# A fused token, attention and mixture-of-experts layer: the expert tiles run two deep over two sets of PSUM banks, and the last tiles are listed in another order

## The chip, the cores and the metric

The kernel runs on one core of one Trainium2 chip. The core has five engines that run their own instruction streams: TensorE (PE, matmuls; PEld are its weight loads), VectorE (DVE), ScalarE (ACT), GpSimd (POOL) and SyncE (SP). SP mostly issues DMAs. Engines wait for each other on semaphores. The metric is device time in microseconds (us).

## The reference

`reference` has three layers. 32 images are cut into 64 patches each and embedded by a gated, noisy linear layer; with 128 text rows per image this gives 32 x 192 = 6144 tokens of 128 features. Then comes attention with 8 heads over each image. Last comes the part that this change touches:

```
logits = xf @ router_w
gate_vals, idx = jax.lax.top_k(logits, 2)
gates = softmax(gate_vals)
for e in range(8):
    h = relu(xf @ w1[e] + b1[e]) @ w2[e] + b2[e]          # 128 -> 512 -> 128
    y = layernorm(xf + h, gamma[e], beta[e])
    out += where(idx == e, gates, 0) * y
```

Everything is in float32. The kernel computes an expert only for the tokens that chose it, so 12288 rows go through an expert.

## The kernel before

The front part works on 16 pairs of images. It ends by scattering each token's row twice into `sorted_d` (HBM), grouped by expert. The expert part then walks over `GRID` = 56 tiles: 47 full tiles of 256 rows (`chunks(g)` = 2) and after them 9 half tiles of 128 rows, for what is left over of each expert. A table `plan`, computed on DVE from the counts, holds for each tile its first row in `sorted_d` and its expert. The first 28 tiles (`EARLY`) are planned when 12 pairs are through (`plan_early`); the rest is planned during tiles 5 to 10, and the halves last.

One tile `g` goes through these stages. Each has its own semaphore.

- SP `load(g)` (L444) brings the rows into `xs[g % 6]` (the buffers xn). It waits until tile g-6 has been read (`b_z`, `b_dest`). `load_weights(g)` (L457) brings one expert's 706.5 KB (w1, w2, biases, layernorm vectors) into `ws[g % 6]`. It waits for `b_y` of tile g-6. SP issues in the fixed order load(g), load_weights(g), load(g+1), ..., so load(g) stands behind the wait of load_weights(g-1), which is for `b_y` of tile g-7.
- PE turns the rows (L874, bank mbk 0), ACT copies them to `xsT` (L616), PE multiplies by w1 (L884, "up", banks sbk 0 and 1), ACT applies relu (L622, `hid`), PE multiplies by w2 (L896, "down", banks avb and mbk 1 in turn).
- DVE adds the residual (L1355, `z`), takes mean and variance (L1368, L1374), and one tile later scales (L1332, then L1362, `y`). ACT gives the square root (L628).
- POOL scatters the rows of y to `expert_d` in token order (L1570).

PE's order is a software pipeline: step t of the loop at L958 issues turn(t+1), up(t), down(t-1). DVE's order is `step_b(old, fin)` with fin = old - 1: the z of tile `old`, then the y of the tile before it. ACT's step t is copy(t+1), relu(t), root(t-2).

After the last tile SP waits for all scatters (L484) and brings the two results of each token back in pieces (L490, `PIECES`). ACT weighs one result (L671) and DVE sums both and the residual, pair by pair (L1453, L1458). SP and ACT store. The buffers for what comes back (`y1`, `y2`) lie over the weight buffers: pairs 0 to 7 over `stk` (ws 0 to 3), pairs 12 to 15 over `pexs` (ws 4 and 5).

Of the kernel before, what the change touches and what calls it, by code (L numbers as in the profile page):

```python
# [7 lines left out]
ALU = mybir.AluOpType  # L8
# [8 lines left out]
P = 128  # L17
# [31 lines left out]
ROOT = 4  # L49
FAR = 1.0e6  # L50
# [5 lines left out]
PIECES = ((0, 1), (1, 1), (2, 2), (4, 2), (6, 2), (8, 4), (12, 4))  # L56

EARLY, EARLY_PAIRS = 28, 12
assert EARLY * G <= 2 * COLS * EARLY_PAIRS - NE * (G - 1)

# [13 lines left out]
def chunks(g):  # L74

    return 2 if g < FULL else 1
# [54 lines left out]
def early_fusion(nc, a, out):  # L131
    ctx = ExitStack()
    with ctx:
# [121 lines left out]
        cnt = sb("cnt", [P, NE])  # L255
        cnti = sb("cnti", [P, NE], I32)
        cntt = sb("cntt", [P, 2, NE], I32)
        ntl = sb("ntl", [P, 2, NE])
# [15 lines left out]
        shift = sb("shift", [P, NE + 1])  # L274
        apart = sb("apart", [P, NE])
        step8 = sb("step8", [P, NE])
        cum = sb("cum", [P, NE])
        past = sb("past", [P, SLOTS, NE])
        pastn = sb("pastn", [P, SLOTS, NE])
# [20 lines left out]
        hid = [room(1024 * i, (FC, G)) for i in range(2)]  # L300
        xsT = [room(2048 + 256 * i, (G,)) for i in range(2)]
# [18 lines left out]
        y1 = [group_of(stk32, 0), group_of(stk32, 3072), group_of(vxf, 0), group_of(flat0, 0)]  # L320
        y2 = [group_of(stk32, 1536), group_of(stk32, 4608), group_of(vxf, 1536), group_of(flat0, 1536)]
# [48 lines left out]
        def _(sp):  # L370
# [65 lines left out]
            def load(g):  # L436
                row = sp.value_load(plan[0:1, 0, g:g + 1], min_val=0, max_val=NE * CAP)
                if g < 6:

                    after(sp, d_sum, EARLY_PAIRS - 6 + g)  # L440
                after(sp, b_z, g - 6)
                after(sp, b_dest, g - 6)
                n = chunks(g)
                sp.dma_start(xs[g % 6][:, 0:n, :], sorted_d[bass.ds(row, n * P), :].rearrange("(c p) d -> p c d", c=n)  # L444
                             ).then_inc(xs_in[g % 6], 16)

            def load_weights(g):
                e = sp.value_load(plan[0:1, 1, g:g + 1], min_val=0, max_val=NE - 1)
# [19 lines left out]
            for g in range(6, GRID):  # L468
                if g == EARLY:
                    sp.wait_ge(plan_made, 2)  # L470
# [4 lines left out]
                if g == FULL:  # L475
                    sp.wait_ge(plan_made, 3)
# [10 lines left out]
            for i, (q, n) in enumerate(PIECES):  # L487
# [4 lines left out]
            for q in range(0, PAIRS, 2):  # L492
# [3 lines left out]
                for s in range(2):  # L496
# [3 lines left out]
                    if q < LATE:  # L500
                        sp.dma_start(out[2 * q + s:2 * q + 4:2, 0:PAT, :].rearrange("q p d -> p q d"),
                                     o[PAT * s:PAT * (s + 1), at + 1:at + 2 * TILES:TILES, :]).then_inc(c_out, 16)
            sp.wait_ge(c_out, 16 * 4 * (PAIRS // 2))

        @block.scalar
        def _(act):
# [103 lines left out]

            def step_b(nxt, cur):
                if 0 <= nxt < GRID:
                    act.wait_ge(b_xt, nxt + 1)
                    after(act, b_up, nxt - 2, 2)
                    n = chunks(nxt) * P
                    act.activation(xsT[nxt % 2][:, 0:n], bank[6][:, 0:n], ACT.Copy).then_inc(b_xs, 1)  # L616
                if 0 <= cur < GRID:
                    after(act, b_dn, cur - 2)
                    n = chunks(cur) * P
                    for c in range(FC):  # L620
                        act.wait_ge(b_up, cur * 2 + c // 2 + 1)
                        act.activation(hid[cur % 2][:, c, 0:n], bank[4 + c // 2][:, (c % 2) * G:(c % 2) * G + n],  # L622
                                       ACT.Relu, bias=ws[cur % 6][:, AT_B1 + c:AT_B1 + c + 1]).then_inc(b_hid, 1)
                if ROOT <= cur - 2 < GRID:
                    old = cur - 2
                    act.wait_ge(b_mv, old + 1)
                    after(act, b_rs, old - 2)
                    act.activation(sd4[old % 2][:, 0:chunks(old)], mv4[old % 2][:, 0:chunks(old), 1], ACT.Sqrt, bias=epsf[:, 0:1]).then_inc(b_sd, 1)  # L628
# [35 lines left out]
            for t in range(5, GRID + 2):  # L664
                step_b(t + 1, t)

            for q in range(PAIRS):
# [4 lines left out]
                ins.then_inc(c_first, 1)  # L672
            for q in range(LATE, PAIRS, 2):
# [8 lines left out]
        def _(pe):  # L682
# [183 lines left out]

            def step_b(nxt, cur, old):
                if 0 <= nxt < GRID:
                    after_dma(pe, xs_in, nxt)
                    if nxt == 0:  # L870
                        after(pe, d_cn, PAIRS - 1)
                    after(pe, b_xs, nxt - 1)
                    for k in range(chunks(nxt)):
                        last = pe.transpose(bank[6][:, k * P:(k + 1) * P], xs[nxt % 6][:, k, 0:D], ident[:, :])  # L874
                    last.then_inc(b_xt, 1)
                if 0 <= cur < GRID:
                    after_dma(pe, ws_in, cur)
                    pe.wait_ge(b_xs, cur + 1)
                    if cur == 0:
                        after(pe, a_pex, PAIRS - 1, MERGED)  # L880
                    n = chunks(cur) * P
                    for c in range(FC):
                        after(pe, b_hid, cur - 1, FC, c + 2 - c % 2)
                        last = pe.matmul(bank[4 + c // 2][:, (c % 2) * G:(c % 2) * G + n],  # L884
                                         ws[cur % 6][:, c * P:(c + 1) * P], xsT[cur % 2][:, 0:n], start=True, stop=True)
                        if c % 2:
                            last.then_inc(b_up, 1)
                if 0 <= old < GRID:
                    if old == 0:
                        after(pe, a_cx, PAIRS - 1, 2)  # L890
                    after(pe, b_z, old - 2)
                    pe.wait_ge(b_hid, old * FC + FC)
                    for k in range(chunks(old)):
                        ok = bank[3 + 4 * (old % 2)][:, k * D:(k + 1) * D]
                        for c in range(FC):
                            last = pe.matmul(ok, hid[old % 2][:, c, k * P:(k + 1) * P],  # L896
                                             ws[old % 6][:, F + c * D:F + (c + 1) * D], start=(c == 0), stop=(c == FC - 1))
                    last.then_inc(b_dn, 1)
# [59 lines left out]
            for t in range(6, GRID + 1):  # L958
                step_b(t + 1, t, t - 1)

        @block.vector
        def _(dve):
# [238 lines left out]
            def plan_early():  # L1201
# [3 lines left out]
                dve.tensor_tensor(cnt[:, :], base[EARLY_PAIRS % 2][:, :], ecap[:, :], ALU.subtract).then_inc(plan_step, 1)  # L1205
                dve.wait_ge(plan_step, 1)
                dve.tensor_copy(cnti[:, :], cnt[:, :]).then_inc(plan_step, 1)
# [433 lines left out]
```

## Time and profile before

| | us |
|---|---|
| median of 3 runs (lowest, highest) | 580.95 (577.95, 589.26) |
| the profiled execution | 582.01 |
| its span in the trace | 580.3 |
| granted TensorE clock, mean over the span | 0.903 |

The span is 1.7 us shorter than the execution's time. Times in rows are counted from the span's start. A timeline row merges like instructions that follow each other: start, length, engine, line, operation, output<-input, count, and in brackets the idle time before it and who ended it. Engines ending in q (SPq, POOLq) are the sequencers, which issue DMAs.

### The profile page before, as it was taken

Reading aid. Unit: us, or ns where it says so; the run is one execution under the profiler, and the core shown is the slowest. Engines: PE = TensorE matmul, PEld = TensorE weight load, DVE = VectorE, ACT = ScalarE, POOL = GpSimd, SP = SyncE. Lnnn points to the kernel's source line nnn. Section 1 sums busy time; section 2 is a strip of 40 time slices with the busy share of each in tenths; the row PEclk is TensorE's granted clock in tenths of the full one; section 3 lists DMA queues with packets and bytes.
Section 4 is the critical chain, followed back from the end, with each engine's and each line's share of the span. In section 5 each row is a group of like instructions: output and inputs, shape, how many; then the busy total and the mean of one; then the engine's idle time right before and its main releaser. Section 6 shows DMA issues by size and latency. Waiting matters only on the chain. (4 is left out here: it accounts for less than half of the span.)

```text
span 580.3 us, 15124 instructions
## 1 busy us (share of the span) xinstructions
PE 463.9 (80%) x4392; PEld 360.8 (62%) x4392; DVE 443.8 (76%) x1760; ACT 342.5 (59%) x791; POOL 310.6 (54%) x446
## 2 busy tenths in 40 slices
PE   3677777886968988879898869899999999997300
PEld 3454444564644665556455559899999999997300
DVE  5864866897857588878777738999878888888577
ACT  4465455766856567667666434666555565656263
POOL 2441021357783176576765866766775555555300
PEclk9787888998998699889889879999999999999855
DMA  5156736437186232133311564888999889879198
GB/s 164 47 161 193 182 92 153 110 92 164 57 217 141 59 101 73 52 102 111 113 41 36 174 236 132 247 270 259 295 324 295 264 268 260 263 255 329 48 380 242
DMA packets 74211, 101.56 MB, mean 175 GB/s; under 512 B 10654, under 2 KB 58177, under 8 KB 74130
## 3 DMA queue, kind: packets, MB, share of 16 engines
q1 hardware_dynamic: 53250, 77.61, 45.5%
q0 software_dynamic: 6416, 12.93, 6.5%
q10 hardware_dynamic: 14464, 10.06, 5.9%
q8 instruction: 36, 0.59, 0.4%
q14 instruction: 45, 0.37, 0.2%
HBM read 74.40 MB, written 32.38 MB: 184 GB/s over the span
## 5 line engine op out<-in xcount | busy, mean ns | idle before, releaser
L1570 POOL DMA_INDIRECT expert_d<-pexs,dest x103 | 106.2, 1031 | 66.6 <-DVE pexs L1362 45.5
L1076 DVE TENSOR_REDUCE mx<-mbk 128x4 f32<-128x768 f32 x96 | 91.3, 951 | 41.4 <-PE mbk L762 40.8
L1556 POOL DMA_INDIRECT sorted_d<-pay,slot x96 | 96.5, 1005 | 39.1 <-issue 26.0
L581 ACT ACTIVATE pexs<-sbk 128x768 f32<-128x768 f32 x96 | 77.5, 807 | 26.5 <-PE sbk L789 25.1
L622 ACT ACTIVATE pexs<-sbk,stk 128x256 f32<-128x256 f32 (+1 forms) x152 | 59.0, 455 | 17.2 <-PE sbk L884 16.9
L884 PE MATMUL sbk<-pexs,stk 128*128 128x256 f32 (+1 forms) x304 | 68.8, 371 | 0.0
L884 PEld LDWEIGHTS sbk<-pexs,stk 128*128 128x128 f32 x304 | 53.1, 194 | 5.5
L762 PE MATMUL mbk<-stk 48*64 48x192 f16 (+1 forms) x512 | 35.6, 265 | 19.6 <-DVE mx L1076 13.1
L789 PE MATMUL sbk<-stk 49*64 49x192 f16 (+1 forms) x512 | 35.7, 268 | 16.5 <-ACT pexs L581 10.2
L1519 POOL TENSOR_TENSOR kept<-h,lnb 128x384 f32<-128x384 f32 x16 | 16.0, 1001 | 53.3 <-DVE h L1051 53.2
L616 ACT ACTIVATE pexs<-mbk 128x256 f32<-128x256 f32 (+1 forms) x56 | 20.3, 363 | 36.1 <-PE mbk L874 35.6
L804 PE MATMUL avb<-pexs,vxs 128*32 128x192 f32 x512 | 39.1, 381 | 1.4 <-issue 0.9
L762 PEld LDWEIGHTS mbk<-stk 48*64 48x64 f16 (+1 forms) x512 | 13.7, 103 | 42.5 <-issue 34.4
L807 PE MATMUL avb<-pexs,vxs 128*32 128x192 f32 x512 | 38.4, 375 | 0.0
L896 PEld LDWEIGHTS avb<-stk,pexs 128*128 128x128 f32 x280 | 34.6, 194 | 1.0
L789 PEld LDWEIGHTS sbk<-stk 49*64 49x64 f16 (+1 forms) x512 | 14.4, 104 | 33.2 <-issue 31.1
L896 PE MATMUL avb<-stk,pexs 128*128 128x128 f32 x280 | 34.7, 277 | 0.0
L896 PEld LDWEIGHTS mbk<-stk,pexs 128*128 128x128 f32 x280 | 34.0, 192 | 1.0 <-issue 0.2
L896 PE MATMUL mbk<-stk,pexs 128*128 128x128 f32 x280 | 34.4, 275 | 0.0
L622 ACT ACTIVATE pexs<-sbk,pexs 128x256 f32<-128x256 f32 (+1 forms) x72 | 28.0, 454 | 7.9 <-PE sbk L884 7.7
L884 PE MATMUL sbk<-pexs 128*128 128x256 f32 (+1 forms) x144 | 31.6, 362 | 0.0
L729 PE MATMUL sbk<-xT,wqkv 128*128 128x384 f32 x64 | 28.3, 571 | 3.5 <-ACT xT L542 3.5
(237 smaller groups left out, 1105.6 us busy)
## 6 DMA issues: line engine op xcount, KB each, us to landing
stk<-pack_d SPq DMA_DIRECT2D x38, 706.5 KB
pexs<-pack_d SPq DMA_DIRECT2D x18, 706.5 KB
stack_d<-kq ACTq DMA_DIRECT2D x48, 192.0 KB, 2.9
stk<-stack_d SPq DMA_DIRECT2D x64, 144.0 KB, 3.2
xn<-sorted_d SPq DMA_DIRECT2D x47, 132.0 KB
pack_d<-in_w SPq DMA_DIRECT2D x16, 256.0 KB
stk<-expert_d SPq DMA_DIRECT2D x6, 384.0 KB, 6.0
xin<-in_xp SPq DMA_DIRECT2D x16, 128.0 KB, 5.2
```

Of the source, the lines that this page charges most:

```text
L581: act.activation(pex[p % 2][m][:, :, :], sbk[:, :, 0:COLS], ACT.Exp, scale=0.25).then_inc(a_pex, 1)
L622: act.activation(hid[cur % 2][:, c, 0:n], bank[4 + c // 2][:, (c % 2) * G:(c % 2) * G + n], ACT.Relu, bias=ws[cur % 6][:, AT_B1 + c:AT_B1 ...
L729: last = pe.matmul(sbk[:, i, 0:COLS], wqkv[:, 1 - i, :], xT[p % 2][:, :], start=True, stop=True)
L762: last = pe.matmul(dst, queries, keys, start=True, stop=True)
L789: last = pe.matmul(dst, keys, queries, start=True, stop=True)
L804: pe.matmul(dst, v[:, 1 + b, head, :], e[3 * g + 2 * pair][:, half, b * SEQ:(b + 1) * SEQ], start=True, stop=False)
L807: last = pe.matmul(dst, v[:, 3 * b, head, :], e[3 * g + 1][:, half, pair * SEQ:(pair + 1) * SEQ], start=False, stop=True)
L884: last = pe.matmul(bank[4 + c // 2][:, (c % 2) * G:(c % 2) * G + n], ws[cur % 6][:, c * P:(c + 1) * P], xsT[cur % 2][:, 0:n], start=True, ...
L896: last = pe.matmul(ok, hid[old % 2][:, c, k * P:(k + 1) * P], ws[old % 6][:, F + c * D:F + (c + 1) * D], start=(c == 0), stop=(c == FC - 1))
L1076: dve.tensor_reduce(dst, mbk[:, :, 0:COLS].rearrange("p h (c s) -> p h c s", c=2), AX.X, ALU.max).then_inc(d_mx, 1)
L1556: pool.indirect_dma_start(sorted_d[:, :], bass.IndirectOffsetOnAxis(ap=slot[p % 6][:, 2 * k + w:2 * k + w + 1], axis=0), pay[p % 6][:, k, ...
L1570: pool.indirect_dma_start(expert_d[:, :], bass.IndirectOffsetOnAxis(ap=dest[fin % 6][:, k:k + 1], axis=0), ye[fin % 4][:, k, :], None, bou ...
```

## The change

- **Two sets of banks.** From tile `DEEP` = 10 on, odd tiles turn their rows into gen 2 and put the up product into gen 0 and gen 1, which the front part no longer uses; even tiles keep mbk 0 and sbk. `xsT` and `hid` get a third buffer each.
- **A deeper lag.** From step 10 on PE's step t is turn(t+2), up(t), down(t-2). ACT follows: copy(t+2), relu(t), root(t-3). DVE's and SP's orders for the tiles are the same as before, as are the six buffers of rows and of weights and what their loads wait for.
- **The list of tiles.** `TILE` gives each place in the walk its size and its slot in the plan: 28 full ones, then 15 full and 9 halves mixed, then 4 full ones (`TAIL`). The plan splits each expert's late tiles in two parts, so that the four last tiles hold no token of the first 12 pairs. This makes `plan_counts` to `plan_rows` longer by some ten small DVE instructions and doubles the width of some.
- **The end.** When tile 51 (`CLOSED` = 52 tiles) has been scattered, SP brings back the pieces of pairs 0 to 11, while the four last tiles are still under way; `y1` and `y2` lie elsewhere for that (a new buffer `spare` takes one group). DVE sums pair 0 ahead of its last but one tile step and pair 1 ahead of its last. Pairs 12 to 15 are brought back after the last scatter.

```diff
+DEEP = 10
-PIECES = ((0, 1), (1, 1), (2, 2), (4, 2), (6, 2), (8, 4), (12, 4))
+PIECES = ((0, 1), (1, 1), (2, 2), (4, 2), (6, 2), (8, 2), (10, 2), (12, 1), (13, 1), (14, 2))
...
+def tile_order():
+    mixed, fulls, halves = [], 0, 0
+    for i in range(OPEN):
+        mixed.append((2, EARLY + i))
+        while (halves + 1) * OPEN <= (i + 1) * HALF:
+            mixed.append((1, FULL + halves))
+            halves += 1
+    return [(2, g) for g in range(EARLY)] + mixed + [(2, FULL - TAIL + i) for i in range(TAIL)]
...
+        def turn_bank(g):
+            return bank[2 if g >= DEEP and g % 2 else 6]
+        def up_bank(g, c):
+            return bank[(0 if g >= DEEP and g % 2 else 4) + c // 2][:, (c % 2) * G:(c % 2) * G + chunks(g) * P]
 ...
-            for i in range(4):
-                last = GRID - 1 - (GRID - 1 - i) % 4
-                sp.wait_ge(ye_out[i], 16 * blocks_to(last, chunks(last) - 1, 4))
+            scattered_below(CLOSED)
+            for i in range(EARLY_PIECES):
+                rows_back(i)
+            store(0)
+            store(2)
+            scattered_below(GRID)
+            for i in range(EARLY_PIECES, len(PIECES)):
+                rows_back(i)
+            for q in range(4, PAIRS, 2):
+                store(q)
 ...
-            for t in range(6, GRID + 1):
+            for t in range(6, DEEP):
                 step_b(t + 1, t, t - 1)
+            turn_rows(DEEP + 1)
+            for t in range(DEEP, GRID + 2):
+                if t + 2 < GRID:
+                    turn_rows(t + 2)
+                if t < GRID:
+                    up(t)
+                if t > DEEP:
+                    down(t - 2)
 ...
-            for t in range(12, GRID + 2):
-                step_b(t - 1, t - 2)
+            for t in range(13, GRID):
+                step_b(t - 1, t - 2)
+            sums(0); step_b(GRID - 1, GRID - 2); sums(1); step_b(-1, GRID - 1)
+            for q in range(2, PAIRS):
+                sums(q)
```

How this moves instructions is best seen on TensorE from step 9 on. Tile 10 has its rows in xn0, tile 11 in xn1, tiles 12 to 15 in xn6 to xn9. Before, steps 9 to 11 stand like this:

```order
L874 MATMUL mbk<-ident,xn0 128x128 x2
L884 MATMUL sbk<-pexs1,stk 128x256 x4
L896 MATMUL avb<-stk,pexs1 128x128 x8
L874 MATMUL mbk<-ident,xn1 128x128 x2
L884 MATMUL sbk<-pexs1,pexs0 128x256 x4
L896 MATMUL mbk<-stk,pexs1 128x128 x8
L874 MATMUL mbk<-ident,xn6 128x128 x2
L884 MATMUL sbk<-pexs1,pexs0 128x256 x4
L896 MATMUL avb<-pexs0,pexs1 128x128 x8
```

After the change the same place in TensorE's stream, steps 9 to 11 and the start of 12, reads:

```order
L952 MATMUL mbk<-ident,xn0 128x128 x2
L962 MATMUL sbk<-pexs1,stk 128x256 x4
L975 MATMUL avb<-stk,pexs0 128x128 x8
L952 MATMUL gen2<-ident,xn1 128x128 x2
L952 MATMUL mbk<-ident,xn6 128x128 x2
L962 MATMUL sbk<-pexs1,pexs0 128x256 x4
L952 MATMUL gen2<-ident,xn7 128x128 x2
L962 MATMUL gen0<-pexs0 128x256 x2
L962 MATMUL gen1<-pexs0 128x256 x2
L975 MATMUL mbk<-stk,pexs1 128x128 x8
L952 MATMUL mbk<-ident,xn8 128x128 x2
```

The rows of tile 12 (xn6) are now turned ahead of the up product of tile 10, one step sooner than before, and the down product of tile 9 has moved behind the up product of tile 11, one step later.

The other place is the end of VectorE's tile work. Before, the last half tile's z (first row) and y (L1362) are followed at once by all sums:

```order
L1355 TENSOR_TENSOR pexs1<-mbk,pexs1 128x128
L1362 SCALAR_TENSOR_TENSOR pexs1<-pexs1,rs4_0,stk 128x128
L1368 BN_STATS stat4<-pexs1 128x6
L1374 BN_AGGR mv4_1<-stat4 128x2
L1332 SCALAR_TENSOR_TENSOR pexs1<-pexs1,mv4_1,stk 128x128
L1351 RECIPROCAL rs4_1<-sd4_1 128x1
L1362 SCALAR_TENSOR_TENSOR pexs1<-pexs1,rs4_1,stk 128x128
L1453 SCALAR_TENSOR_TENSOR stk<-stk,kept0 128x128 x3
```

Now the sum of pair 0 stands ahead of the step with the z of tile 55 (L1466), and that of pair 1 ahead of the last y (the last row):

```order
L1561 SCALAR_TENSOR_TENSOR stk<-stk,kept0 128x128 x3
L1566 TENSOR_TENSOR stk<-stk,kept0 128x384
L1443 SCALAR_TENSOR_TENSOR pexs1<-pexs1,mv4_0,stk 128x128 x2
L1450 TENSOR_SCALAR first<-xn7,stk 128x2
L1454 SCALAR_TENSOR_TENSOR dest1<-first,xn7 128x2
L1457 TENSOR_TENSOR pexs1<-xn7,stk 128x256
L1462 RECIPROCAL rs4_0<-sd4_0 128x2
L1466 TENSOR_TENSOR pexs1<-mbk,pexs1 128x256
L1473 SCALAR_TENSOR_TENSOR pexs1<-pexs1,rs4_0,stk 128x128 x2
L1479 BN_STATS stat4<-pexs1 128x6 x2
L1485 BN_AGGR mv4_1<-stat4 128x2 x2
L1561 SCALAR_TENSOR_TENSOR stk<-stk,kept1 128x128 x3
```

The tiles at the end are full ones (128x256), and two of the sixteen sums have moved in between them.

## Rows read from the trace of the kernel before

**Rows 1.** The page: busy tenths in 40 slices of 14.5 us, PE and DMA.
```profile
PE   3677777886968988879898869899999999997300
DMA  5156736437186232133311564888999889879198
```
**Rows 2.** Windows by stage: length, busy time of PE, PEld, DVE, ACT, POOL (instructions), granted clock, DMA share, GB/s.
```profile
380.30:518.70 138.40, 138.08 (x962) 130.32 (x962) 119.19 (x512) 81.77 (x223) 86.83 (x85) 1.00 0.88 275
518.70:542.10 23.40, 20.21 (x171) 19.17 (x170) 20.05 (x96) 14.10 (x53) 12.75 (x13) 1.00 0.73 257
```
**Rows 3.** Timeline of full steps 42 to 44.
```profile
504.04 0.38 PE L874 MATMUL mbk<-ident,xn 128*128 128x128 f32 x2
504.31 0.42 DVE L1355 TENSOR_TENSOR pexs<-mbk,pexs 128x256 f32<-128x256 f32 x1 [0.35 <-PE mbk L896]
504.65 0.61 DVE L1362 SCALAR_TENSOR_TENSOR pexs<-pexs,rs 128x128 f32<-128x128 f32 x2
505.47 0.34 SPq L457 DMA_DIRECT2D pexs<-pack_d  x1
506.61 0.34 SPq L444 DMA_DIRECT2D xn<-sorted_d  x1
507.77 0.38 PE L874 MATMUL mbk<-ident,xn 128*128 128x128 f32 x2
```
**Rows 4.** DMA issues between 504 and 508 us.
```profile
xn<-sorted_d SPq DMA_DIRECT2D x1, 66.0 KB
```
**Rows 5.** Timeline: the first half tile's rows are turned, one block (x1).
```profile
515.24 0.27 PE L874 MATMUL mbk<-ident,xn 128*128 128x128 f32 x1
```
**Rows 6.** Windows of 0.4 us, columns as in rows 2: the DMAs of that load.
```profile
506.00:506.40 0.40, 0.40 (x5) 0.40 (x4) 0.40 (x2) 0.40 (x2) 0.37 (x1) 1.00 0.20 62
...
508.00:508.40 0.40, 0.40 (x4) 0.38 (x3) 0.36 (x2) 0.21 (x1) 0.40 (x1) 1.00 1.06 410
...
509.20:509.60 0.40, 0.40 (x4) 0.35 (x3) 0.37 (x3) 0.40 (x2) 0.00 (x0) 1.00 0.77 275
509.60:510.00 0.40, 0.40 (x5) 0.37 (x4) 0.36 (x3) 0.40 (x2) 0.24 (x1) 1.00 0.09 28
```
**Rows 7.** Chain of waits among the half tiles: one load of rows, start, length.
```profile
529.97 4.82 DMA xn<-sorted_d
```
**Rows 8.** Timeline among the half tiles: a turn that waited for its rows.
```profile
532.25 0.33 PE L874 MATMUL mbk<-ident,xn 128*128 128x128 f32 x1 [1.66 <-DMA xn<-sorted_d]
```
**Rows 9.** The page, DMA issues: size, median us to landing.
```profile
stk<-stack_d SPq DMA_DIRECT2D x64, 144.0 KB, 3.2
```
**Rows 10.** DMA issues from 520 us on: the shortest landing.
```profile
out<-pexs SPq DMA_DIRECT2D x4, 128.0 KB, 2.4
```
**Rows 11.** Timeline near step 11, while DVE still works on the plan.
```profile
383.97 0.35 SPq L457 DMA_DIRECT2D stk<-pack_d  x1
384.06 0.38 PE L874 MATMUL mbk<-ident,xn 128*128 128x128 f32 x2
386.46 0.42 DVE L1355 TENSOR_TENSOR pexs<-mbk,pexs 128x256 f32<-128x256 f32 x1
387.62 0.35 SPq L457 DMA_DIRECT2D stk<-pack_d  x1
```
**Rows 12.** Chain of waits at the end: from the last y on.
```profile
544.65 0.36 DVE pexs L1362
...
545.21 0.97 POOL expert_d L1570
...
546.48 2.11 DMA expert_d<-pexs,dest
...
548.68 0.33 SPq L490
...
558.75 0.80 DVE stk L1453 x3
...
560.13 0.80 DVE stk L1453 x3
...
576.13 0.56 DVE pexs L1458
```
**Rows 13.** Timeline at the end: ACT's first weighing.
```profile
551.67 0.98 ACT L671 ACTIVATE stk<-stk,kept 128x128 f32<-128x128 f32 x3 [7.25 <-DMA stk<-expert_d]
```
**Rows 14.** Windows of 10 us, columns as in rows 2: clock beside PE's gaps.
```profile
280.00:290.00 10.00, 7.59 (x93) 4.45 (x95) 6.59 (x22) 6.45 (x11) 7.82 (x12) 0.83 0.51 147
530.00:540.00 10.00, 7.89 (x67) 7.39 (x66) 7.81 (x39) 5.97 (x23) 4.39 (x5) 1.00 0.75 274
```

More of the change, by code:

```diff
@@ L436, in load @@
             def load(g):
-                row = sp.value_load(plan[0:1, 0, g:g + 1], min_val=0, max_val=NE * CAP)
+                row = sp.value_load(plan[0:1, 0, slot_of(g):slot_of(g) + 1], min_val=0, max_val=NE * CAP)
                 if g < 6:
@@ L491, in _, with store @@
                                  ).then_inc(c_in[i], 16)
-            for q in range(0, PAIRS, 2):
+            def store(q):
                 sp.wait_ge(c_sum, q + 2)
@@ L609, in gate_exp, with rows_turned @@
                 act.activation(gex[p % 2][:, :], gap[p % 2][:, :], ACT.Exp).then_inc(a_gex, 1)
-            def step_b(nxt, cur):
[L612 to L628, printed above, removed]
+            def rows_turned(g):
+                act.wait_ge(b_xt, g + 1)
+                after(act, b_up, g - 3, 2)
+                n = chunks(g) * P
+                act.activation(xsT[g % 3][:, 0:n], turn_bank(g)[:, 0:n], ACT.Copy).then_inc(b_xs, 1)
@@ new lines, in hidden, with root @@
+            def hidden(g):
+                after(act, b_dn, g - 3)
+                n = chunks(g) * P
+                for c in range(FC):
+                    act.wait_ge(b_up, g * 2 + c // 2 + 1)
+                    act.activation(hid[g % 3][:, c, 0:n], up_bank(g, c), ACT.Relu,
+                                   bias=ws[g % 6][:, AT_B1 + c:AT_B1 + c + 1]).then_inc(b_hid, 1)
+            def root(g):
+                if ROOT <= g < GRID:
+                    act.wait_ge(b_mv, g + 1)
+                    after(act, b_rs, g - 2)
+                    act.activation(sd4[g % 2][:, 0:chunks(g)], mv4[g % 2][:, 0:chunks(g), 1], ACT.Sqrt, bias=epsf[:, 0:1]).then_inc(b_sd, 1)
@@ L865, in count @@
                 last.then_inc(pe_rank, 1)
-            def step_b(nxt, cur, old):
[L868 to L898, printed above, removed]
@@ new lines, in turn_rows, with up @@
+            def turn_rows(g):
+                after_dma(pe, xs_in, g)
+                if g == 0:
+                    after(pe, d_cn, PAIRS - 1)
+                after(pe, b_xs, turned_before(g))
+                for k in range(chunks(g)):
+                    last = pe.transpose(turn_bank(g)[:, k * P:(k + 1) * P], xs[g % 6][:, k, 0:D], ident[:, :])
+                last.then_inc(b_xt, 1)
+            def up(g):
+                after_dma(pe, ws_in, g)
+                pe.wait_ge(b_xs, g + 1)
+                if g == 0:
+                    after(pe, a_pex, PAIRS - 1, MERGED)
+                for c in range(FC):
+                    after(pe, b_hid, up_before(g), FC, c + 2 - c % 2)
+                    last = pe.matmul(up_bank(g, c), ws[g % 6][:, c * P:(c + 1) * P], xsT[g % 3][:, 0:chunks(g) * P],
+                                     start=True, stop=True)
+                    if c % 2:
+                        last.then_inc(b_up, 1)
@@ new lines, in down @@
+            def down(g):
+                if g == 0:
+                    after(pe, a_cx, PAIRS - 1, 2)
+                after(pe, b_z, g - 2)
+                pe.wait_ge(b_hid, g * FC + FC)
+                for k in range(chunks(g)):
+                    ok = bank[3 + 4 * (g % 2)][:, k * D:(k + 1) * D]
+                    for c in range(FC):
+                        last = pe.matmul(ok, hid[g % 3][:, c, k * P:(k + 1) * P],
+                                         ws[g % 6][:, F + c * D:F + (c + 1) * D], start=(c == 0), stop=(c == FC - 1))
+                last.then_inc(b_dn, 1)
@@ L900, in _ @@
+            def step_b(nxt, cur, old):
+                turn_rows(nxt)
+                if cur >= 0:
+                    up(cur)
+                if old >= 0:
+                    down(old)
             tokens(0); tokens(1); turn_biases(); embed(0); tokens(2); embed(1); tokens(3); embed(2); turn_x(0)
@@ L1240, in _ @@
             full = ntl[:, 1, :]
+            both_parts = parts[:, :, :].rearrange("p a e -> p (a e)")
             def plan_counts():
@@ L1254, in plan_counts @@
                 dve.wait_ge(plan_step, 15)
[L1255 to L1266 removed]
+                dve.tensor_tensor(parts[:, 0, :], ntl[:, 2, :], full, ALU.min).then_inc(plan_step, 1)
```

164 lines of the change are left out of this document (109 added, 55 removed).

## The prediction

> **What bounds the kernel now.** I read the page's slices first. From about 370 us on PE's row is all nines until it falls off at about 540 us [rows 1]: the expert tiles are PE's. The windows by stage say how tightly. From step 10 (380.3 us) to the first half tile (518.7 us), PE works 138.08 of 138.40 us at the full clock, and DMA 0.88 of the time [rows 2]. That is 37 full tiles in 138.4 us, 3.73 us each. Among the nine half tiles PE idles 3.2 us of 23.4 us [rows 2], and the timeline shows for what: a turn waits 1.66 us for its rows [rows 8], which were 4.82 us under way [rows 7]. The last y ends at 545.0 us, the scatter has landed at 548.6 us, ACT weighs from 551.67 us on, and then DVE sums one pair every 1.38 us (558.75 to 560.13 us) up to 576.7 us; the last stores take the 3.6 us to the span's end [rows 12, 13]. So there are two limits in a row: PE up to 542.1 us, then 38.2 us of tail.
>
> Both parts of the change aim at waits. The bank sets and the deeper lag can only remove waits of PE inside the tiles, and among the full ones there are 0.3 us of these in 138.4 us [rows 2]. They gain nothing there. The question is what they cost.
>
> **The lag and the prefetch.** The loads of rows are tied to the finished tiles: load(g) leaves SP after y of tile g-7, and DVE computes that y just behind z of tile g-6, which waits for down(g-6). In the timeline of step 43 (PE starts it at 504.04 us) z comes at 504.31, y ends at 505.26, the weights leave at 505.47 and the rows at 506.61 us [rows 3]. That row load is of tile 47: it moves 66 KB, half of a full tile's [rows 4], and PE turns tile 47, the first with one block, at 515.24 us, three steps later [rows 5]. So rows leave 2.57 us after the end of the down they hang on, and PE wants them 8.6 us after that.
>
> After the change down(41) is issued one step later and turn(47) one step sooner. Between the end of the step that holds down(g-6) and the start of the step that turns g there were three steps; now there is one. At an unchanged pace the rows would leave 3.73 - 2.57 = 1.16 us ahead of the turn. The six buffers and their waits were not changed.
>
> How long do the rows take? Behind the pair of issues of 505.47 and 506.61 us, DMA is nearly idle at 506.0 us, runs at up to 410 GB/s, and falls to 28 GB/s at 509.6 us [rows 6]. Rows stand behind the weights in the same queue, so they land at about 509.6 us, 3.0 us after their issue; 144 KB elsewhere take 3.2 us [rows 9]. Bounds: 2.4 us, the shortest landing of a like size [rows 10], and 4.82 us in the crowded halves [rows 7]. I take 3.0. The turn then starts 2.57 + 3.0 = 5.6 us after the end of that down.
>
> The loop that this makes spans two steps: start(s) >= end of step s-2 + 5.6. So two steps take at least 3.73 + 5.6 = 9.33 us, 4.66 us each instead of 3.73. PE waits 0.93 us a step on average; it may come as one wait of 1.9 us every second step. Weights lose one step of their lead too, but keep two (7.46 us from a point 1.43 us into the first), enough for the roughly 3.7 us in which their transfer is over (505.47 to at most 509.2 us).
>
> The Trainium skill speaks against the change here (DMA: Bandwidth & Descriptors, Anatomy of one DMA): a DMA has about 2.0 us of fixed cost, most of it the write receipt, beside bytes over 436 GB/s. By that alone a lead of 1.16 us can't cover a load, of whatever size. Our rows are stricter, since the load also queues behind 706.5 KB of weights. The page's price for a lone load is a rival below.
>
> **The sum for the tiles.** Step 10 holds no down and two turns, so the deeper order fills its pipe first. DVE is late here, because it still computes the plan: z is at 386.46 and the weights leave at 387.62 us, 3.6 instead of 1.43 us behind the step's start at 384.06 [rows 11]. Steps 10 and 11 are short or still fed, and step 12 starts at about 388.5 (before: 387.8). With 1.5 us more for the late DVE (bounds 0 and 4; the plan is also some ten small instructions longer) I count from 390. From step 12 to step 54 there are 21 double steps: 21 x 9.33 = 195.9 us. Three of the even tiles are halves, each 1.84 us shorter on PE: -5.5. Where z, y or rows are of a half the loop is shorter by a few tenths: -2.6 in all. Step 54 starts at 577.8, step 55 at 581.5 us, and its up and the three downs left (four times 1.85 us) end at 588.9 us. Before, the last down ended at 542.1: **+46.8 us**. The 3.2 us of waits among the halves are gone in this, since no stretch has halves alone any more.
>
> **The sum for the tail.** Tile 51's y comes 1.3 us into step 55; its scatter needs 0.97 + 0.3 + 2.1 us [rows 12], and pair 0 is with ACT about 3.0 us behind SP's issue (548.68 to 551.67 us) and weighed 1 us later [rows 12, 13]: 8.9 us into step 55. DVE reaches that sum at about 7.6, so it waits 1.3 us, sums (1.4), does the full step of tile 55 (3.3), sums pair 1 (1.4) and does the last y (1.5): the last y ends 16.5 us into step 55, at 598.0 us. Behind it stand 14 sums instead of 16, with all their data there: the 4.7 MB of 12 pairs need some 12 us of DMA at 400 GB/s, and pairs 12 to 15 leave SP 3.7 us after the last y and are wanted 13.8 us after it. 14 x 1.38 = 19.3, and 3.6 for the stores: the span ends at 620.9 us. Before, 35.3 us lay between last y and end, now 22.9; but the last y now lies 9.1 instead of 2.9 us behind the last down, since the tiles are full and two sums stand between them. Net **-6.2 us**.
>
> 580.3 + 46.8 - 6.2 = 620.9 us of span. With the 1.7 us around the span of the profiled execution this is 622.6; the median of the runs lies 1.1 us under the profiled execution. I say **622 us**, 7% slower.
>
> **Rivals.**
> - *The rows land sooner,* since DMA has less to do per us. With 2.4 us [rows 10] a double step takes 8.7 us: 21 x 0.6 = 13 us less, 609 us. For it: the queue is emptier. Against it: it was already empty when the weights of rows 6 began. The skill's fixed cost and 132 KB over 436 GB/s would give the same 609 us. Chance 0.18.
> - *PE's gaps cost its clock.* In the front part a window with PE 7.6 of 10 us busy has 0.83 of the clock; among the halves one with 7.9 of 10 us has 1.00 [rows 14]. PE will be busy some 80%. If the granted clock is 0.9 on average, a step's work is 4.14 us and a double step 0.4 us longer: 9 us more, 631 us. The skill (TensorE: Matmul & The Clock Gate, HAM oscillation) tells of a kernel in which DMA waits between matmuls bring the throttle back at each tile; at half the clock throughout PE alone would need 7.5 us a step, which no row here suggests. Chance 0.17.
> - *The other side: the rows come in time.* If load(g) were released a step sooner than I read it, PE would stay dense. Then the tiles end at 542.1 - 3.2 = 538.9, the last y at 548.0, the span at 570.9 us, and a run takes 572 us, 1.5% faster. It is decided by one number: rows must land within 1.16 us of their issue, or leave 1.9 us sooner. Against it: the shortest landing is 2.4 us. Chance 0.06.
> - *Nothing in the tiles moves, and the tail gains nothing either,* because DVE waits for pair 0 and holds the last tiles: about 580 us. It needs the same failure of the argument. Chance 0.02.
> - The forecast itself, double steps of 9.1 to 9.6 us: chance 0.57.
>
> **The numbers.** 622 us. Low end: the early landing with no loss from the plan, 603. High end: the clock's cost on top of landings of 3.5 us, 642. That leaves out some 0.18. A change of 2% is about what a measurement of this kernel can tell. Slower by over 2% holds all cases but the last two rivals and what is unforeseen: 0.92. Same 0.05, faster 0.03.
>
> **What would show it.** Right: from 390 us on PE busy 75 to 85% where it was 100%; waits of PE's turn for xn<-sorted_d in about every second step, some 1.9 us each and some 40 us in all; SP's issue of rows within about 3 us ahead of the turn that uses them; DMA share down to about 0.7. In the tail: the first expert_d loads issued some 5 us into the last up step, the last y followed by 14 sums without a gap, some 23 us before the end. Wrong: full steps still 3.73 us apart would fell the argument on the lead; waits of PE's up for weights would mean that the weights were mis-sized; a granted clock under 0.95 from 390 to 580 us would speak for the second rival; a gap among the sums would mean that the early loads came late.

## The result, and the profile after

The changed kernel takes 662.23 us (median of 10 runs, 656.68 to 670.04); beside it, on the same chip, the kernel before took 584.47 us (10 runs, 577.95 to 589.55). The ratio is **1.134, interval 1.128 to 1.140**: slower by 13%, where 7% was forecast. 662 us is outside the range of 603 to 642.

| | before | after | forecast |
|---|---|---|---|
| time of a run, us | 584.47 | 662.23 | 622 |
| span of the profiled execution, us | 580.3 | 660.4 | 620.9 |
| PE busy, us | 463.9 | 489.4 | |
| end of the last down, us | 542.1 | 628.8 | 588.9 |
| end of the last y, us | 545.0 | 636.9 | 598.0 |

The page of the kernel after, busy tenths of PE, its granted clock and DMA in 40 slices of 16.5 us, set against [rows 1]:

```profile
PE   4687778889788888889678967777686767585900
PEclk9969779989789997889879989998988788887965
DMA  5265564464713212421565855665646455645398
```

The row of nines is gone: from slice 23 (380 us) on PE is busy six to eight tenths, DMA four to seven where it was eight or nine, and the clock drops below nine tenths in several slices. Windows of the tiles' stretch, with the columns of [rows 2]:

```profile
390.00:440.00 50.00, 36.86 (x244) 33.32 (x243) 33.37 (x148) 20.56 (x56) 25.36 (x25) 1.00 0.63 198
440.00:500.00 60.00, 43.37 (x277) 39.41 (x275) 35.54 (x145) 22.92 (x65) 25.13 (x24) 0.94 0.58 185
500.00:560.00 60.00, 44.29 (x252) 39.90 (x253) 26.78 (x117) 22.09 (x66) 16.55 (x18) 0.83 0.53 171
560.00:610.00 50.00, 33.53 (x201) 30.01 (x200) 26.05 (x114) 17.65 (x54) 15.73 (x17) 0.86 0.54 170
```

PE works 158.0 of 220 us, 72%, and part of that at a clock of 0.83 to 0.94. What PE waits for, from its waits between 380 and 610 us (waited for; us in total, times, longest):

```profile
PE mbk L952 <- DMA xn<-sorted_d: 50.7, 20, 4.3
PE gen L952 <- DMA xn<-sorted_d: 14.8, 9, 2.6
```

Nothing else is listed for PE's matmuls: 65.5 us of waits, all at the turn (L952), all for rows. None is for weights. The chain of waits shows the loop. L952 is the turn, L962 up, L975 down, L1466 z, L1473 y, L506 SP's issue of weights; the DMA line starts when the rows have been issued and ends when they have landed:

```profile
443.90 0.44 PE mbk L952 x2
444.34 1.73 PE sbk L962 x8
446.07 1.80 PE avb L975 x16
447.96 0.09 DVE pexs L1466
448.56 0.35 DVE pexs L1473
449.12 0.34 SPq L506
450.26 5.26 DMA xn<-sorted_d
455.56 0.44 PE mbk L952 x2
456.00 3.27 PE sbk L962 x8
459.27 1.93 PE avb L975 x16
...
463.89 3.37 DMA xn<-sorted_d
467.30 0.44 PE mbk L952 x2
467.74 1.73 PE sbk L962 x8
469.47 1.80 PE avb L975 x16
```

One round covers two steps: turn, up and down of one step, then z, y, weights, rows, landing. The step between lies inside the wait. The rounds shown take 11.66 and 11.74 us; 9.33 was forecast. In the second, up takes 3.27 in place of 1.73 us: the same eight matmuls at the lower of the clock's two levels (1.2 instead of 2.4 GHz), just after a wait. The granted clock from 455.8 to 459.4 us is 0.53, against 1.00 from 467.5 to 469.5 us in the third.

How the rows come in: the issues of xn and the time to landing (min, median, max) between 380 and 620 us, then windows of 0.4 us (columns of [rows 2]) around the load issued at 473.66 us, which is of a half tile (66 KB), and the turn that it lets go:

```profile
DMA to landing us min/median/max: 3.0/3.6/5.3
```
```profile
476.00:476.40 0.40, 0.00 (x0) 0.00 (x0) 0.40 (x3) 0.00 (x0) 0.00 (x0) 1.00 0.88 298
476.40:476.80 0.40, 0.00 (x0) 0.00 (x0) 0.36 (x3) 0.00 (x0) 0.00 (x0) 1.00 0.11 31
```
```profile
478.48 0.33 PE L952 MATMUL mbk<-ident,xn 128*128 128x128 f32 x1 [3.23 <-DMA xn<-sorted_d]
```

By 476.4 us the DMA engines have all but drained, 2.8 us after the issue (31 GB/s from there to 477.2 us). PE starts its turn at 478.48 us, 4.8 us after it.

The tail, from the chain at the end and SP's and ACT's timeline:

```profile
625.49 2.70 SPq L540 DMA_DIRECT2D stk<-expert_d  x6
628.45 0.99 ACT L737 ACTIVATE stk<-stk,kept 128x128 f32<-128x128 f32 x3 [1.14 <-DMA stk<-expert_d]
```
```profile
630.05 0.77 DVE stk L1561 x3
634.34 0.77 DVE stk L1561 x3
636.33 0.61 DVE pexs L1473 x2
636.94 0.80 DVE stk L1561 x3
655.70 0.56 DVE stk L1566
```

Two sums (630.05, 634.34) lie ahead of the last y (636.33 to 636.94), the other 14 follow without a gap until 656.3 us. From the last down to the end it is 31.6 us, against 38.2 before: -6.6 us.

### The profile page after: what moved, and what is told of

Read it like the earlier page. It is cut to its first block, busy times and chain, and to the rows that moved or that the text cites. A ratio compares the mean times of both kernels' runs of the same rounds, so it can differ in the third digit from the quotient of the medians.

```text
span 660.4 us, 15140 instructions
## 1 busy us (share of the span) xinstructions
PE 489.4 (74%) x4392; PEld 378.1 (57%) x4392; DVE 448.2 (68%) x1768; ACT 342.7 (52%) x791; POOL 308.5 (47%) x447
## 4 chain that ended last, share of the span: by engine, by line
PE 19%; DMA 12%; DVE 11%; issue 6%; SPq 4%; POOL 2%; ACT 1%; DVEq 0%; ACTq 0%; POOLq 0%
DMA xn<-sorted_d 12%; PE sbk L962 7%; PE avb L975 6%; DVE pexs L1473 2%; PE mbk L952 2%; SPq L486 1%; POOL sorted_d L1671 1%; SPq L506 1%; PE gen L962 1%; DVE stk L1561 1%; PE mbk L975 1%; DVE pexs L1443 1%; DVE stat L1479 1%; DVE stk L1566 1%; DVE vxs L1561 0%
## 5 line engine op out<-in xcount | busy, mean ns | idle before, releaser
L1462 DVE RECIPROCAL rs<-sd 128x2 f32<-128x2 f32 (+1 forms) x52 | 8.5, 163 | 77.7 <-ACT sd L691 77.6
L962 PE MATMUL sbk<-pexs,stk 128*128 128x256 f32 (+1 forms) x184 | 55.3, 458 | 0.0
L952 PE MATMUL mbk<-ident,xn 128*128 128x128 f32 x63 | 15.4, 326 | 50.7 <-DMA xn<-sorted_d 50.7
L677 ACT ACTIVATE pexs<-mbk 128x256 f32<-128x256 f32 (+1 forms) x33 | 12.3, 372 | 74.5 <-PE mbk L952 74.4
L684 ACT ACTIVATE pexs<-sbk,stk 128x256 f32<-128x256 f32 (+1 forms) x92 | 36.9, 463 | 22.3 <-PE sbk L962 22.1
L962 PEld LDWEIGHTS sbk<-pexs,stk 128*128 128x128 f32 x184 | 41.1, 241 | 6.4
L883 PE MATMUL avb<-pexs,vxs 128*32 128x192 f32 x512 | 38.2, 375 | 1.4 <-issue 1.3
L952 PEld LDWEIGHTS mbk<-ident,xn 128*128 128x128 f32 x63 | 7.8, 158 | 54.6 <-DMA xn<-sorted_d 54.6
L975 PEld LDWEIGHTS avb<-stk,pexs 128*128 128x128 f32 x288 | 37.6, 204 | 1.2
L975 PE MATMUL avb<-stk,pexs 128*128 128x128 f32 x288 | 37.3, 285 | 0.0
L886 PE MATMUL avb<-pexs,vxs 128*32 128x192 f32 x512 | 36.5, 359 | 0.0
L975 PE MATMUL mbk<-stk,pexs 128*128 128x128 f32 x272 | 33.4, 275 | 0.0
L975 PEld LDWEIGHTS mbk<-stk,pexs 128*128 128x128 f32 x272 | 33.0, 192 | 0.7
## 6 DMA issues: line engine op xcount, KB each, us to landing
stk<-pack_d SPq DMA_DIRECT2D x38, 706.5 KB, 4.5
pexs<-pack_d SPq DMA_DIRECT2D x18, 706.5 KB, 4.7
```

The costliest lines, as they stand in the source:

```text
L684: act.activation(hid[g % 3][:, c, 0:n], up_bank(g, c), ACT.Relu, bias=ws[g % 6][:, AT_B1 + c:AT_B1 + c + 1]).then_inc(b_hid, 1)
L883: pe.matmul(dst, v[:, 1 + b, head, :], e[3 * g + 2 * pair][:, half, b * SEQ:(b + 1) * SEQ], start=True, stop=False)
L886: last = pe.matmul(dst, v[:, 3 * b, head, :], e[3 * g + 1][:, half, pair * SEQ:(pair + 1) * SEQ], start=False, stop=True)
L952: last = pe.transpose(turn_bank(g)[:, k * P:(k + 1) * P], xs[g % 6][:, k, 0:D], ident[:, :])
L962: last = pe.matmul(up_bank(g, c), ws[g % 6][:, c * P:(c + 1) * P], xsT[g % 3][:, 0:chunks(g) * P], start=True, stop=True)
L975: last = pe.matmul(ok, hid[g % 3][:, c, k * P:(k + 1) * P], ws[g % 6][:, F + c * D:F + (c + 1) * D], start=(c == 0), stop=(c == FC - 1))
```

## The experiments

All kernels were compared with the kernel before on the same chip; ratios are to it.

**The old lag, all else kept.** This undoes the one part that the forecast blames. The cut shows TensorE's order; ScalarE's goes back with it, to copy(t+1), relu(t), root(t-2).

```diff
-            for t in range(DEEP, GRID + 2):
-                if t + 2 < GRID:
-                    turn_rows(t + 2)
+            for t in range(DEEP, GRID + 1):
+                if t + 1 < GRID:
+                    turn_rows(t + 1)
                 if t < GRID:
                     up(t)
-                if t > DEEP:
-                    down(t - 2)
+                down(t - 1)
```

> The changed kernel with the old lag: from step 10 on turn(t+1), up(t), down(t-1) on TensorE and root(t-2) on ScalarE; the two bank sets, the new list of tiles and the early tail stay. Theory A (the deeper lag leaves the loads of rows 1.2 us of lead, and the loop of two steps is what costs): TensorE is dense again from step 10 on, 3.73 us a full tile, the last down ends near 539 us, the tail keeps its 31.6 us, the time is 570 to 578 us. Theory B (the mixed list of tiles or the second bank set is what costs): still over 640 us.

Measured: 571.32 us, ratio 0.976 (0.971 to 0.980). Its windows (length, PE busy, clock, DMA share, GB/s):

```profile
440.00:480.00 40.00, 40.00 (x293) 1.00 0.89 285
480.00:520.00 40.00, 40.00 (x301) 1.00 0.94 306
```

PE is dense again. One edit takes 91 us away and turns 13% slower into 2.4% faster. This is also the time that the rival "the rows come in time" had worked out, 572 us.

**The deep lag alone**, with the old order of tiles and the old tail (it changes `TILE`, the pieces' waits and the place of the sums back).

> The changed kernel with the deeper lag, but with the tiles in the order of before (47 full, then 9 halves), all pieces brought back after the last scatter and all sums behind the last tile. Theory A: the loss stays, double steps of 10.5 to 11.3 us, the time is that of the changed kernel plus the 6.6 us that its tail gained, less a few us in the halves: 660 to 672 us. Theory B: near 585 us.

Measured: 657.43 us, ratio 1.116 (1.111 to 1.122), 3 us under the low end expected. PE's waits between 380 and 620 us, in an execution of 668.76 us:

```profile
PE mbk L949 <- DMA xn<-sorted_d: 36.5, 17, 4.0
PE gen L949 <- DMA xn<-sorted_d: 23.6, 14, 2.4
```

Nearly all of the loss is the lag's: 1.116 of 1.134. The rest is not nothing. The intervals lie apart, so under the deep lag the new list and the new tail together cost some 1.8% more, although the tail for its part gains 6.6 us. No run shows which part of the list costs that.

**Eight row buffers, rows issued two tiles ahead of the weights**, on top of the whole change: the lead is given back, the deep lag stays. (Two pieces of the tail are merged into others, to free the two buffers' places.)

```diff
-        xs_in, ws_in, ye_out = sems("xs_in", 6), sems("ws_in", 6), sems("ye_out", 4)
+        xs_in, ws_in, ye_out = sems("xs_in", 8), sems("ws_in", 6), sems("ye_out", 4)
...
-                after(sp, b_z, g - 6)
+                after(sp, b_z, g - 8)
...
-                load(g)
+                if g + 2 < GRID:
+                    load(g + 2)
                 load_weights(g)
```

> The changed kernel with eight row buffers instead of six; SyncE issues load(g+2) ahead of load_weights(g), so rows have two steps more of lead (three again, as before the change); three pieces of the tail are merged into two to free semaphores. The lag, ScalarE's order and the banks stay. Theory A: TensorE waits for rows no more, full steps of 3.73 us, 570 to 582 us. Theory C (the loop that counts runs over ScalarE's late root: VectorE sits idle 78 us ahead of the reciprocal that waits for it): little changes, over 630 us.

Measured: 586.26 us, ratio 1.002 (0.998 to 1.006), 4 us over the high end expected by theory A. PE's waits between 375 and 545 us, and one stretch of its timeline:

```profile
PE sbk L965 <- DMA stk<-pack_d: 5.1, 5, 2.7
PE gen L965 <- DMA stk<-pack_d: 1.3, 2, 0.7
PE mbk L955 <- DMA xn<-sorted_d: 0.2, 1, 0.2
```
```profile
451.35 3.56 PE L965 MATMUL sbk<-pexs,stk 128*128 128x256 f32 x8 [2.74 <-DMA stk<-pack_d]
```

The waits for rows are gone (0.2 us), and with them 76 us. So theory C, a loop over ACT's late root, is out, and the missing lead of the rows was most of the loss. It was not all of it: the last run below has the same eight buffers and the same pieces at the old lag, and takes 571.65 us. What is left of the deep lag's cost, some 3%, goes with a next limit: waits for weights, 8.2 us in all with two more rows of 0.9 us each for pexs<-pack_d. One of 2.74 us is followed by an up at the lower clock level, 3.56 us. That the waits for weights are all of it was not tested.

**Rows one tile ahead, six buffers.** Only the order of SP's two issues changes: load(g+1) stands ahead of load_weights(g).

> The changed kernel with six row buffers, and one swap in SyncE's order: load(g+1) is issued ahead of load_weights(g), so it waits for z of tile g-5 alone and stands in front of the weights. Theory A: rows leave about 0.6 us after the down they hang on instead of 2.6 and do not queue behind 706.5 KB; landing 2.4 to 3.0 us later, a double step needs at most 3.97 + 0.6 + 3.0 = 7.6 us, that is hardly more than TensorE's own 7.46: 572 to 590 us. Theory C: over 630 us. If landing is slow whatever stands in front (3.6 us and more), double steps come to 8.2 us and the time to about 605 us.

Measured: 595.61 us, ratio 1.018 (1.013 to 1.023), between theory A's 572 to 590 us and the 605 us named for slow landings. PE's waits between 380 and 545 us, landings between 380 and 550 us, and a piece of the chain (L1469 is z):

```profile
PE mbk L955 <- DMA xn<-sorted_d: 10.9, 12, 1.5
PE gen L955 <- DMA xn<-sorted_d: 4.7, 7, 1.9
```
```profile
DMA to landing us min/median/max: 2.2/2.9/5.7
```
```profile
446.59 0.44 DVE pexs L1469
447.19 3.65 DMA xn<-sorted_d
```

The down ahead of this z ends at 446.50 us, so the rows leave 0.7 us after it instead of 2.4. The median landing is shorter too, but the 15 landings that lie on this kernel's chain between 389 and 545 us still take 3.63 us in the mean. Issuing the rows first brings 67 of the 91 us back; how much of that is the earlier issue and how much the place in the queue, this run does not separate.

**Filling PE's wait.** Eight transposes without use, in each step, keep PE working while it would wait for rows. This tests the second rival, that the gaps cost clock.

```diff
                 if t > DEEP:
                     down(t - 2)
+                if t + 3 < GRID:
+                    after(pe, b_z, t - 3)
+                    for _ in range(8):
+                        pe.transpose(bank[3 + 4 * ((t - 1) % 2)][:, 2 * P:3 * P], ident[:, :], ident[:, :])
```

> The changed kernel with eight more 128x128 transposes of the identity at the end of each TensorE step from 10 on (0.9 us a step at the full clock), into a half of a bank that nothing reads. They stand ahead of the turn that waits for its rows and behind the last down, so they lie inside the wait wherever it is longer than 0.9 us; nothing waits for them. If the falls of the clock are part of the loss (the profile has 0.74 to 1.00 in the tiles), they close most gaps, the clock stays near 1.00 and the time falls by 5 to 15 us, to 647 to 657 us. If the clock costs nothing that counts, the time stays or grows by up to 0.9 us in each step whose wait was short, some 20 of them: 662 to 680 us.

Measured: 658.18 us, ratio 1.120 (1.111 to 1.128) where the change has 1.134, 1 us above the range expected if the clock is part of the loss. Windows as in the kernel after, and a piece of its chain:

```profile
440.00:500.00 60.00, 53.31 (x373) 48.69 (x373) 36.40 (x146) 23.72 (x66) 26.56 (x26) 0.97 0.61 189
500.00:560.00 60.00, 51.92 (x392) 48.36 (x393) 33.06 (x143) 25.66 (x78) 19.82 (x21) 1.00 0.60 190
```
```profile
465.93 1.78 PE avb L975 x16
467.71 0.87 PE mbk L1061 x8
468.58 0.41 PE gen L952 x2
```

The clock does come back (500 to 560 us: 1.00, was 0.83). On the chain between 389 and 618 us four ups lie over 2 us instead of nine, which saves some 8 us. But the filler (L1061) is on the chain six times, 5 us, and the 19 landings there take 3.98 us in the mean, against 3.72 us for 20 in the kernel after: 5 us more. These three terms would make the time 2 us longer, and it is 4 us shorter; the rest was not traced, nor why the landings are longer here. What the run shows is that the clock, given back, buys little, since the loop runs through the rows.

**Smaller weights.** From tile 12 on the loads of weights bring 322 KB instead of 706 KB; the columns left out keep another expert's weights, and the instructions of the compute engines stay as they are.

```diff
-                sp.dma_start(ws[g % 6], pack_d[bass.ds(e, 1), :, :].rearrange("a p f -> (a p) f")).then_inc(ws_in[g % 6], 16)
+                skip = 0 if g < 12 else 768
+                sp.dma_start(ws[g % 6][:, skip:WROW], pack_d[bass.ds(e, 1), :, skip:WROW].rearrange("a p f -> (a p) f")).then_inc(ws_in[g % 6], 16)
```

> The changed kernel, but from tile 12 on a tile's load of weights brings only the last 645 of its 1,413 columns (322 KB in place of 706 KB); the skipped columns keep another expert's weights, so the values of y are wrong while every instruction of the compute engines stays. It prices how much of the rows' landing is time in the queue behind the weights. Theory Q (queueing): the rows, issued 0.3 to 0.6 us behind the weights and landing after 3.6 us in the middle, wait for the weights' packets on the same 16 DMA engines (at about 300 GB/s 706 KB take 2.4 us, 322 KB 1.1 us); the landing falls by about 1 to 1.3 us, to 2.4 to 2.6 us, 21 double steps become 21 to 27 us shorter and the time is 632 to 643 us, a ratio to before of 1.08 to 1.10. Theory F (the landing is a fixed cost of a transfer, whatever stands ahead of it): landing stays at 3.4 to 3.7 us and the time within 6 us of the changed kernel's (655 to 665 us, ratio 1.12 to 1.14). If besides the landing the clock recovers, the time falls further, to 620 to 630 us.

Measured: 632.73 us, ratio 1.076 (1.066 to 1.087). Landings of rows between 380 and 600 us:

```profile
DMA to landing us min/median/max: 2.3/2.8/3.5
```

The landing falls by 0.8 us in the middle and the time by 29.5 us. Theory Q holds in kind, though 0.8 is less than the 1 to 1.3 it asked for; F, a fixed cost whatever stands ahead, is refuted. On the chain 20 landings have a mean of 2.88 us (3.72 after): 17 us. Of the nine full ups at the lower clock level on the chain of the kernel after, three are left: 9 us.

**Which parts of the rest are worth something, at the old lag.** Three more kernels: the old tail put back (mixed list kept), the second set of banks taken out, and rows issued ahead of the weights.

> The old lag, the two bank sets and the new list of tiles, but the old tail: everything brought back after the last scatter, all sums behind the last tile. Against the old lag with the early tail (571 us): if the early tail is worth what the traces say, 2.8 us for two sums and some 8 us for the loads that were waited for, about 580 us, near the kernel before; if the gain came from the mixed list instead (3.2 us of waits among the halves), it stays near 573 us.

> The old lag, one set of banks as before, the new list of tiles and the early tail. Only the banks differ from the run of 571 us. Theory: the second set removes a wait that was not there (0.3 us in 138 us), so the time is the same within 1 us.

> The old lag with everything else of the change, and load(g+1) issued ahead of load_weights(g). Rows then have three steps and 3.1 us of lead. The run with the old lag has about 1.8 us of waits of TensorE left in 160 us, so at most 2 us can be gained: 569 to 572 us.

Measured: 588.22 us with the old tail (ratio 1.000, 0.996 to 1.005); 574.22 us with the old banks (0.972, 0.965 to 0.978); 575.45 us with rows first (0.980, 0.974 to 0.985). The first against 0.976 says that the early tail earns 2.4% of the time, some 14 us, where some 11 us were expected, and the list with the second banks nothing that can be measured. In the chain of the kernel with the old tail the last scatter and the way back to the first weighing stand between last y and sums:

```profile
555.10 2.21 DMA expert_d<-pexs,dest
559.67 4.99 DMA stk<-expert_d
564.68 0.99 ACT stk L734 x3
565.70 0.35 DVE stk L1552
```

There the last y ends at 550.2 us and the span at 588.6, 38.4 us; with the early tail they are at 545.9 and 568.7 us, 22.8 us. The intervals of old and new banks overlap: the second set has no measurable worth at this lag. Rows first gains nothing either, where rows are in time already. Both lie 3 us over what was expected of them (within 1 us of 571; 569 to 572), which is no more than the noise of these runs.

**The old lag with eight row buffers.** The two remedies together, in search of a better version.

> The old lag of one step with the rest of the change, and eight buffers of rows whose loads are issued two tiles ahead of the weights'. With the old lag the rows' landing is covered already (PE is busy 40.00 of 40 us between 440 and 520 us in the run with the old lag), so the theory that rows matter only where the lag has eaten the lead expects no gain: 568 to 577 us, ratio 0.97 to 0.985. A theory by which earlier rows always help (DVE and the weights' loads get slack too) expects 560 to 566 us, under a ratio of 0.967. In the deep-lag kernel the same loads left small waits for weights; if those come here too, it is slower, 577 to 583 us.

Measured: 571.65 us, ratio 0.970 (0.961 to 0.978), not to be told apart from the old lag alone. The theory that rows matter only where the lag has eaten the lead stands. Against the kernel with the same buffers and the deep lag (1.002) it also prices what the deep lag costs once the rows are in time: 3.3%, some 15 us. The best versions are thus those with the old lag and the early tail, 2.0 to 3.0% faster than the kernel before; the simplest of them has the old banks too.

## Why the prediction was right in direction and wrong in size

The mechanism was right: the deeper lag takes the lead of the rows, and a loop of two steps through their load sets the pace. The step that failed is the price of one round, 9.33 us. The 18 rounds from step 16 (411.45 us) to step 52 (609.93 us) take 11.03 us each. Two terms of the round are mis-sized, the landing (point 3) and PE's work at the full clock (point 4).

1. **"Lead falls from three steps to one."** Right. The loop has the links that the forecast gave it, and both ways of cutting it (the old lag, earlier rows) bring 67 to 91 us back. All PE waits are for xn<-sorted_d.
2. **Rows issued 2.57 us after the down.** Right: the down that ends at 447.87 us has its rows issued at 450.26, 2.4 us later, and from 461.20 to 463.89 it is 2.7. Missed: a 66 KB pad store (L450) that SP issues between weights and rows in eight of the steps. It was in the source, and not in step 43, which I read. Four of the eight fall on the chain, as here:

```profile
427.36 0.34 SPq L506
428.47 0.35 SPq L450
429.62 3.45 DMA xn<-sorted_d
```

   It makes each of these issues 1.1 us later. In three rounds the way to the rows' issue does not lead over a down at all, but from up over relu and root to y (from 503.82, 546.64 and 589.54 us on); there the rows leave 3.3 to 4.2 us after the up.
3. **"I take 3.0" for the landing.** This is the first mis-sized term. On the chain 20 landings take 3.16 to 5.26 us, 3.72 in the mean. I had taken the drain of the packets [rows 6] for the landing; the load of 473.66 us shows up to 2 us between the two. (Both are loads of 66 KB. Between 380 and 620 us the medians are 3.4 us for 66 KB and 3.6 us for 132 KB, so the size matters little.) The Trainium skill (DMA: Bandwidth & Descriptors, Anatomy of one DMA) says that most of the roughly 2 us of fixed cost is the write receipt after the last byte. Its figures are for DMAs that GpSimd issues, while these are SyncE's; the gap seen here agrees with them. The forecast put the queue at 3.0 us and nothing for such a gap behind it. The two add up: the run with smaller weights shows the queue's part (-0.8 us for 384 KB less), and at 322 KB ahead of the rows 2.8 us remain. (A slip beside it: by the Trainium skill's figures the first rival's landing is 2.3 us, which gives 607 and not 609 us.)
4. **The pace of a step, 3.73 us, on the loop.** The second mis-sized term, and the rival "PE's gaps cost its clock" (9 us) in stronger form. Nine of the 21 ups on the chain are full ones at the lower level, at 2.96 to 3.42 us; a tenth is of a half tile, 1.71 instead of 0.89 us (granted clock 0.50 from 535.5 to 537.3 us). Five downs are slow in part. The turn after a wait takes 0.44 instead of 0.22 us, since it no longer overlaps the work before it. I had made the rival exclusive with the forecast; it is a part of it, because the low stretches here follow the waits that the loop makes, and the slow up lies on the loop. The Trainium skill (TensorE: Matmul & The Clock Gate, HAM oscillation) tells of DMA waits that bring the throttle back at each tile; here it comes back in about every second round.
5. **"21 double steps from 390 us."** The frame held at its ends: step 12 starts at 389.9 us, and the up of step 54 at 618.2. Between them lie 228.3 us where 187.8 were forecast, +40.5, and that is the whole miss (last down: +39.9, span: +39.5). The largest terms of it on the chain:

| term | worked out | us |
|---|---|---|
| landing | 20 x (3.72 - 3.0) | 14.4 |
| ups at the lower level | 28.75 for nine, 9 x 1.73 at the full clock | 13.2 |
| up of a half tile at the lower level | 1.71 - 0.89 | 0.8 |
| slow downs | 13.1 for five, 5 x 1.80 | 4.1 |
| turn after a wait | 20 x (0.44 - 0.22) | 4.4 |
| pads ahead of the rows | 4 x 1.12 | 4.5 |
| sum | | 41.4 |

   That the sum comes so near to 40.5 is in part luck, because terms left out of it cancel. The rows leave 2.4 instead of 2.57 us after a down, which takes off some 2.5 us over the rounds. The three rounds over relu and root skip the down. The halves, on the other hand, save less than the 8.1 us that the forecast gave them, since only three of their ups and one of their downs lie on the chain. Nor are there 21 equal rounds: step 13 to step 16 is one way of three steps (15.15 us) over DVE, which still works on the plan (L1420 to L1432) there, and steps 53 and 54 start without a wait.

6. **Weights' lead of two steps is enough.** Right for the kernel as changed, only because the rows held it up: no wait of up for weights. With the rows' waits cured it proves too small: 8.2 us of waits in the eight-buffer kernel, landings of rows at 4.7 us in the middle, and a time no better than before. Even cured, the deep lag loses 3.3% to the old one with the same buffers.
7. **The tail, -6.2 us.** Right: -6.6. First loads of expert_d at 625.5 us (3.8 us into the last up step, 5 forecast), 14 sums without a gap, the last y 8.1 us after the last down (9.1) and 23.5 us ahead of the end (22.9). At the old lag the span is 11.6 us shorter than before; this term and the 3.2 us of waits among the halves gave 9.4.
8. **The signs named ahead.** PE busy 75 to 85%: 72. Waits for xn of some 40 us: 65.5. DMA share about 0.7: 0.53 to 0.63. A clock under 0.95 for the second rival: yes, from 440 us on. All lie past the forecast on the same side. With smaller weights the landings are shorter and fewer ups are slow, so part of the clock's cost goes with the landings; the other way round, transposes gave the clock back and the landings stayed long.
9. **The range.** Its low end, 603 us, is not what its terms give: 609 less the 1.5 us for the plan is 607.5. The high end, 642, added landings of 3.5 us and 9 us for the clock; the landings alone came to 3.72 us, and the clock to 18 us with the slow downs (13.2 + 0.8 + 4.1).

One thing stays open: why landings on the chain spread from 3.2 to 5.3 us. The two longest (5.26 and 4.77 us) carry no pad ahead of them. POOL's scatter runs on the DMA engines in the same stretches; no run here took it away.

## What to carry to other kernels

A load that is released by the last stage of a pipeline loses a step of lead for every step that the pipeline is deepened at either end: count the steps between the release and the first use, after the change, and deepen the buffers with the lag or leave both alone. Count this for every load of the loop: here eight buffers for the rows alone brought the time back only to that of the kernel before. Once a loop closes through a DMA, price its landing as queue plus completion, up to the consumer's start and not to the last packet, and price the compute in the loop at the clock that its waits will leave it. Every issue that some steps put between the release and the load counts, so read more than one step.

## What the runs showed of the hardware that was not expected

- Packets and landing are up to 2 us apart: with DMA nearly empty from 476.4 us on (31 GB/s), a 66 KB load still let its reader go only at 478.5 us.
- The time to landing goes with what stands ahead in the queue: medians of 3.6 us behind 706.5 KB, 2.8 us behind 322 KB, 2.9 us where rows go ahead of the weights. It is not the only thing: with eight buffers, where rows go ahead of the weights too and hardly anybody waits for them, it is 4.7 us, at a DMA share of 0.84 (390 to 545 us).
- The length of a wait does not decide the clock by itself: in the kernel after, turns that had waited 1.66 us (443.90 us) and 2.38 us (467.30 us) were followed by ups at full speed, one that had waited 2.08 us (455.56 us) by an up of 3.27 us. In the eight-buffer kernel a single wait of 2.74 us in an otherwise dense stretch was followed by 3.56 us. Transposes that filled the waits kept the clock at 0.93 to 1.00.
